# Query and key staging in four places, a negated mean in the norms, and new order tables

### What does this kernel compute?

```python
mod = (_silu(L0_c) @ L0_wmod).reshape(L0_c.shape[0], 6, 1, -1)
sa, ca, ga, sb, cb, gb = (mod[:, 0], ..., mod[:, 5])
ga = (2 * (ga >= 0) - 1) * jnp.maximum(jnp.abs(ga), 0.25)       # gb likewise
h = _layernorm(x, axis=-1) * (1 + ca) + sa
x = x + ga * _L0_attn_ref(h, ...)   # qkv = h @ w_qkv.T + b; causal softmax with ALiBi; @ w_out.T + b_out
h = _layernorm(x, axis=-1) * (1 + cb) + sb
x = x + gb * _L0_ffn_ref(h, ...)    # p = softmax(h @ gate_W.T); scale = count(p > 0.3) * p
                                    # sum over experts of scale * (h @ expert_W.T), then @ out_W.T
```

### What does the change do?

`qk_st` has four places instead of two, and `qk_hi` of tile n waits only for the store of the same tile of the batch before. In the norms GpSimd writes the negated mean into a new small tile, and the norm adds it where it subtracted the mean. All five order tables and CHAIN are new; the stores of queries and keys, the norms and the softmax's own DMAs stand in other places of their streams. The core of the diff:

```diff
-        qk_st = sb("qk_st", [P, 2, 2, S], F16)
+        qk_st = sb("qk_st", [P, 4, 2, S], F16)
...
-                if n >= 2:
-                    wait(act, f"qk_stored{n - 2}", (b + 1) * 32)
-                else:
-                    wait(act, f"qk_stored{n + 2}", b * 32)
-                nc.scalar.activation(qk_st[:, k, 0, :], ps[:, BANK["qk", n], :], ACT.Identity,
+                wait(act, f"qk_stored{n}", b * 32)
+                nc.scalar.activation(qk_st[:, n, 0, :], ps[:, BANK["qk", n], :], ACT.Identity,
...
                 q.tensor_scalar(ve[:], mv[:, :, 1], EPS, None, ALU.add).then_inc(s[ve_sem], 1)
-                wait(pool, ve_sem, b + 1)
+                q.tensor_scalar(nm[:], mv[:, :, 0], -1.0, None, ALU.mult).then_inc(s[ve_sem], 1)
+                wait(pool, ve_sem, (b + 1) * 2)
...
-                    q.tensor_scalar(xn[:, t, :], xt[:, t, :], mv[:, t, 0:1], rs[:, t:t + 1], ALU.subtract,
+                    q.tensor_scalar(xn[:, t, :], xt[:, t, :], nm[:, t:t + 1], rs[:, t:t + 1], ALU.add,
                                     ALU.mult).then_inc(s[xn_sem], 1)
...
 ACT_AT = {
-    ... 19: [("qk_hi", 2, 1), ("vst", 0, 1)],
+    ... 17: [("negm", 2, 0), ("qk_hi", 2, 1)], 19: [("vst", 0, 1)],
 POOL_AT = {
-    0: [("finish", 0, -3)], 2: [("norm_c", 0, -2), ("norm_a", 0, 2)], 7: [("spread", 2, 0)], 9: [("finish", 1, -3)],
-    10: [("hh_c", 0, -2)], 12: [("spread", 3, 0)], 18: [("hl_c", 0, -2)], 19: [("hh_c", 1, -2)],
-    23: [("hl_c", 1, -2), ("om", 0, -1)], 24: [("om", 1, -1)], 26: [("ol", 0, -1), ("ol", 1, -1)], 27: [("hh_a", 0, 2)],
+    4: [("spread", 0, 0), ("spread", 1, 0), ("spread", 2, 0)], 5: [("norm_c", 0, -2)], 11: [("spread", 3, 0)],
+    13: [("finish", 1, -3)], 15: [("hh_c", 0, -2), ("hl_c", 0, -2)], 19: [("hh_c", 1, -2)], 22: [("hl_c", 1, -2)],
+    23: [("norm_a", 0, 2)], 24: [("om", 0, -1), ("om", 1, -1)], 25: [("ol", 0, -1)], 27: [("ol", 1, -1)],
...
 SP_AT = {
-    1: [("load_ga", 0, -1)], 8: [("load_aug", 1, 0), ("store_ou", 3, -1)], 9: [("load_o", 0, -1)], 11: [("load_z", 0, -1)],
-    14: [("store_qk", 1, 1)], 16: [("load_c", 0, -1), ("store_qk", 0, 1)], 18: [("store_res", 0, -3)],
-    19: [("load_stack", 0, 1)], 20: [("load_aug", 2, 0), ("load_gb", 0, -2)], 21: [("store_rz", 0, -1), ("store_ou", 0, 0)],
+    1: [("store_ou", 2, -1)], 3: [("store_ou", 3, -1)], 5: [("load_ga", 0, -1)], 7: [("store_qk", 0, 1)],
+    9: [("load_z", 0, -1), ("load_gb", 0, -2)], 16: [("store_qk", 1, 1)],
+    18: [("load_o", 0, -1), ("store_rz", 0, -1), ("load_stack", 0, 1)], 19: [("load_aug", 2, 0)], 20: [("load_rz", 0, -1)],
...
```

More of the change, by code:

```diff
@@ L21 @@
 SLOTS = 16
[L27 to L30, removed]
+CHAIN = [("qk", 0, 1, (0, 1, 2)), ("qk", 1, 1, (3, 5, 6)), ("qk", 2, 1, (7, 8, 9)),
+         ("v", 0, 1, (11, 12, 13)), ("qk", 3, 1, (15, 16, 17)), ("v", 1, 1, (20, 22, 24)),
+         ("moe", 0, -2, (25, 26, 27)), ("moe", 1, -2, (29, 30, 31)), ("out", 0, -1, (34, 35, 36)),
+         ("out", 1, -1, (38, 39, 40)), ("moe", 2, -2, (41, 42, 43)), ("moe", 3, -2, (45, 46, 47))]
 BANK = {("pv", 0): 7, ("pv", 1): 7, ("pv", 2): 7, ("pv", 3): 7, ("mt", 0): 7, ("mt", 1): 7, ("mt", 2): 7,
@@ L35 @@
 PE_AT = {
[L36 to L40, removed]
[4 rows of a table added]
 }
 ACT_AT = {
-    3: [("negm", 1, 0)], 4: [("z0", 3, -3)], 6: [("qk_hi", 0, 1)], 9: [("ou", 3, -1)], 10: [("qk_hi", 1, 1)],
@@ L44 @@
[L44 to L47, removed]
+    3: [("negm", 1, 0)], 5: [("z0", 3, -3), ("ou", 3, -1)], 6: [("qk_hi", 0, 1)], 9: [("qk_hi", 1, 1)],
@@ L48 @@
+    12: [("hf_c", 0, -2)], 15: [("hf_c", 1, -2)], 17: [("negm", 2, 0), ("qk_hi", 2, 1)], 19: [("vst", 0, 1)],
+    20: [("ou", 0, 0)], 23: [("gate_exp", 0, -2)], 24: [("qk_hi", 3, 1)], 27: [("hf_a", 0, 2)], 29: [("negm", 3, 0)],
+    30: [("oh", 0, -1), ("oh", 1, -1)], 31: [("z0", 0, -2)], 32: [("vst", 1, 1)], 35: [("ou", 1, 0)], 38: [("z0", 1, -2)],
+    39: [("hf_a", 1, 2)], 42: [("negm", 0, 1)], 44: [("ou", 2, 0)], 47: [("z0", 2, -2)],
 }
 DVE_AT = {
-    0: [("zs", 2, -3), ("rmax", 1, 0)], 3: [("bn_c", 2, -2), ("bn_c", 3, -2)], 4: [("ag_c", 0, -2)],
@@ L51 @@
[L51 to L55, removed]
+    0: [("zs", 2, -3), ("rmax", 1, 0)], 3: [("bn_c", 2, -2), ("bn_c", 3, -2), ("ag_a", 0, 2)], 4: [("ag_c", 0, -2)],
@@ new lines @@
+    5: [("zs", 3, -3)], 9: [("qk_lo", 0, 1)], 12: [("qk_lo", 1, 1)], 15: [("rmax", 2, 0)], 17: [("invert", 0, -1)],
+    18: [("qk_lo", 2, 1)], 21: [("gate_max", 0, -2)], 24: [("gate_sum", 0, -2)], 25: [("rmax", 3, 0)],
+    26: [("qk_lo", 3, 1)], 30: [("gate_p", 0, -2), ("bn_a", 0, 3)], 31: [("gate_count", 0, -2), ("gate_scale", 0, -2)],
+    32: [("bn_a", 1, 3), ("zs", 0, -2)], 36: [("rmax", 0, 1)], 38: [("bn_a", 2, 3)], 39: [("zs", 1, -2)],
+    41: [("bn_a", 3, 3)], 42: [("ot", 0, -1)], 43: [("ot", 1, -1), ("bn_c", 0, -1)], 45: [("bn_c", 1, -1)],
@@ L56 @@
 }
 POOL_AT = {
-    0: [("finish", 0, -3)], 2: [("norm_c", 0, -2), ("norm_a", 0, 2)], 7: [("spread", 2, 0)], 9: [("finish", 1, -3)],
-    10: [("hh_c", 0, -2)], 12: [("spread", 3, 0)], 18: [("hl_c", 0, -2)], 19: [("hh_c", 1, -2)],
-    23: [("hl_c", 1, -2), ("om", 0, -1)], 24: [("om", 1, -1)], 26: [("ol", 0, -1), ("ol", 1, -1)], 27: [("hh_a", 0, 2)],
-    30: [("hl_a", 0, 2)], 31: [("xg", 0, -1)], 35: [("hh_a", 1, 2), ("spread", 0, 1)], 36: [("x1", 0, -1)],
-    40: [("hl_a", 1, 2), ("x1", 1, -1)], 47: [("spread", 1, 1)],
+    4: [("spread", 0, 0), ("spread", 1, 0), ("spread", 2, 0)], 5: [("norm_c", 0, -2)], 11: [("spread", 3, 0)],
@@ L63 @@
+    13: [("finish", 1, -3)], 15: [("hh_c", 0, -2), ("hl_c", 0, -2)], 19: [("hh_c", 1, -2)], 22: [("hl_c", 1, -2)],
+    23: [("norm_a", 0, 2)], 24: [("om", 0, -1), ("om", 1, -1)], 25: [("ol", 0, -1)], 27: [("ol", 1, -1)],
+    32: [("xg", 0, -1)], 33: [("hh_a", 0, 2)], 35: [("hl_a", 0, 2), ("x1", 0, -1)], 42: [("hh_a", 1, 2)],
+    43: [("hl_a", 1, 2)], 44: [("x1", 1, -1)], 46: [("finish", 0, -2)],
 }
 SP_AT = {
-    1: [("load_ga", 0, -1)], 8: [("load_aug", 1, 0), ("store_ou", 3, -1)], 9: [("load_o", 0, -1)], 11: [("load_z", 0, -1)],
@@ L66 @@
-    14: [("store_qk", 1, 1)], 16: [("load_c", 0, -1), ("store_qk", 0, 1)], 18: [("store_res", 0, -3)],
-    19: [("load_stack", 0, 1)], 20: [("load_aug", 2, 0), ("load_gb", 0, -2)], 21: [("store_rz", 0, -1), ("store_ou", 0, 0)],
-    22: [("load_a", 0, 3)], 23: [("load_rz", 0, -1), ("store_qk", 2, 1), ("load_stack", 1, 1)], 24: [("store_qk", 3, 1)],
-    31: [("load_aug", 3, 0)], 35: [("load_aug", 0, 1)], 36: [("load_stack", 2, 1)], 44: [("load_stack", 3, 1)],
-    45: [("store_ou", 1, 0)], 47: [("store_ou", 2, 0)],
+    1: [("store_ou", 2, -1)], 3: [("store_ou", 3, -1)], 5: [("load_ga", 0, -1)], 7: [("store_qk", 0, 1)],
@@ new lines @@
+    9: [("load_z", 0, -1), ("load_gb", 0, -2)], 16: [("store_qk", 1, 1)],
+    18: [("load_o", 0, -1), ("store_rz", 0, -1), ("load_stack", 0, 1)], 19: [("load_aug", 2, 0)], 20: [("load_rz", 0, -1)],
+    21: [("load_a", 0, 3)], 23: [("store_ou", 0, 0), ("load_stack", 1, 1)], 24: [("load_aug", 3, 0)],
+    25: [("load_c", 0, -1), ("store_qk", 2, 1)], 31: [("store_res", 0, -3), ("store_qk", 3, 1)], 32: [("store_ou", 1, 0)],
+    33: [("load_stack", 2, 1)], 39: [("load_aug", 0, 1), ("load_stack", 3, 1)], 42: [("load_aug", 1, 1)],
@@ L143, in build @@
         ve_a = sb("ve_a", [P, QT], F32)
+        nm_a = sb("nm_a", [P, QT], F32)
         rs_a = sb("rs_a", [P, QT], F32)
@@ L166, in build @@
         ve_c = sb("ve_c", [P, QT], F32)
+        nm_c = sb("nm_c", [P, QT], F32)
         rs_c = sb("rs_c", [P, QT], F32)
@@ L362, in store_qk @@
                 both = 1 - n % 2
-                sp.dma_start(qk_d[n % 2, n // 2, :, both:both + 2, :], qk_st[:, n % 2]).then_inc(
+                sp.dma_start(qk_d[n % 2, n // 2, :, both:both + 2, :], qk_st[:, n]).then_inc(
                     s[f"qk_stored{n}"], 16)
-                sp.dma_start(qk_d[n % 2, n // 2, :, 2 * (n % 2), :], qk_st[:, n % 2, 0]).then_inc(s[f"qk_stored{n}"], 16)
+                sp.dma_start(qk_d[n % 2, n // 2, :, 2 * (n % 2), :], qk_st[:, n, 0]).then_inc(s[f"qk_stored{n}"], 16)
             def load_stack(b, g):
@@ L856, in qk_lo @@
                 kk = n % 2
-                v.scalar_tensor_tensor(qk_st[:, kk, 1, :], ps[:, BANK["qk", n], :],
-                                       bqk[:, 2 * kk + n // 2:2 * kk + n // 2 + 1], qk_st[:, kk, 0, :], ALU.add,
+                v.scalar_tensor_tensor(qk_st[:, n, 1, :], ps[:, BANK["qk", n], :],
+                                       bqk[:, 2 * kk + n // 2:2 * kk + n // 2 + 1], qk_st[:, n, 0, :], ALU.add,
                                        ALU.subtract).then_inc(s["qk_lo"], 1)
@@ L1056, in _, with norm @@
             q = nc.gpsimd
-            def norm(b, xt, xn, mv, ve, rs, aggr, ve_sem, rs_sem, xn_sem, turned_sem):
+            def norm(b, xt, xn, mv, ve, nm, rs, aggr, ve_sem, rs_sem, xn_sem, turned_sem):
                 wait(pool, aggr, (b + 1) * QT)
                 q.tensor_scalar(ve[:], mv[:, :, 1], EPS, None, ALU.add).then_inc(s[ve_sem], 1)
```

(7 more changed lines are left out.)

### What does the profiler show before the change?

The page is one execution under the profiler, slowest core; times in us unless marked ns, Lnnn a source line. Parts: engine busy times, 40 slices in busy tenths (PEclk is TensorE's granted clock), DMA queues, the critical chain, the costliest instruction groups (busy, mean ns, idle before and its releaser), DMA issues. The chain is left out here.

```text
span 1785.4 us, 63491 instructions
## 1 busy us (share of the span) xinstructions
PE 1526.1 (85%) x25172; PEld 1092.0 (61%) x25172; DVE 1272.8 (71%) x2889; ACT 1137.5 (64%) x2338; POOL 1127.6 (63%) x1128
## 2 busy tenths in 40 slices
PE   6888888888988889898888889888888988888865
PEld 5556666666666656665666666666666666666542
DVE  4777777777777777677777777777777777777611
ACT  1367666666766666676666667666666666676631
POOL 4225566667666666766666676666667656674564
PEclk9789999999999999999999899999999989999876
DMA  5234445554445455344545444454554445555320
GB/s 169 63 119 126 136 144 152 166 147 126 125 137 153 149 160 155 119 125 137 145 151 166 140 133 129 140 158 141 157 164 122 127 122 156 146 148 152 103 77 27
DMA packets 197790, 241.54 MB, mean 135 GB/s; under 512 B 22286, under 2 KB 147670, under 8 KB 197494
## 3 DMA queue, kind: packets, MB, share of 16 engines
q1 hardware_dynamic: 197500, 237.48, 44.5%
HBM read 135.06 MB, written 101.81 MB: 133 GB/s over the span
## 5 line engine op out<-in xcount | busy, mean ns | idle before, releaser
L919 DVE TENSOR_REDUCE mxp<-ps 128x4 f32<-128x512 f32 (+1 forms) x1536 | 874.9, 597 | 199.6 <-PE ps L676 187.6
L748 ACT ACTIVATE prob<-ps 128x512 f32<-128x512 f32 (+1 forms) x1536 | 787.3, 525 | 251.6 <-PE ps L661 222.6
L661 PE MATMUL ps<-qs,kz 50*128 50x128 f16 (+2 forms) x3584 | 546.1, 251 | 24.1 <-DVE mxp L919 16.7
L676 PE MATMUL ps<-kz,qs 49*128 49x128 f16 (+1 forms) x4096 | 560.9, 243 | 5.3 <-DVE mxp L919 5.3
L661 PEld LDWEIGHTS ps<-qs,kz 50*128 50x128 f16 x3584 | 304.2, 98 | 125.8 <-ACT prob L748 66.8
L676 PEld LDWEIGHTS ps<-kz,qs 49*128 49x128 f16 x4096 | 340.3, 100 | 42.6 <-DVE mxp L919 7.9
L1101 POOL TENSOR_TENSOR om<-oc,rz 128x512 f32<-128x512 f32 x64 | 80.5, 1278 | 345.6 <-DMA rz<-rz_d 345.6
L656 PE MATMUL ps<-mk 64*128 64x256 bf16 x1024 | 208.5, 286 | 47.9 <-ACT prob L748 42.8
L575 PE MATMUL ps<-hh_a,wqkv_hi 64*128 64x512 f16 x512 | 159.4, 403 | 99.5 <-DVE qk_st L857 98.2
L722 PE MATMUL ps<-prob,va 128*32 128x384 f32 (+2 forms) x3072 | 237.7, 381 | 0.0
L672 PE MATMUL ps<-mk 64*128 64x256 bf16 x1024 | 212.8, 291 | 1.3 <-DVE mxp L919 1.3
(11 more groups left out here) (129 smaller groups left out, 3328.0 us busy)
## 6 DMA issues: line engine op xcount, KB each, us to landing
qk_d<-qk_st SPq DMA_DIRECT2D x128, 256.0 KB, 4.1
ou_d<-ou SPq DMA_DIRECT2D x128, 256.0 KB, 2.6
qs<-qk_d SPq DMA_DIRECT2D x256, 96.0 KB, 2.5
kz<-qk_d SPq DMA_DIRECT2D x256, 96.0 KB, 2.6
xa<-in_L_attn_x SPq DMA_DIRECT2D x32, 512.0 KB, 4.7
qk_d<-qk_st SPq DMA_DIRECT2D x128, 128.0 KB, 5.0
oc<-ou_d SPq DMA_DIRECT2D x32, 512.0 KB, 5.0
xc<-in_L_attn_x SPq DMA_DIRECT2D x32, 512.0 KB, 5.8
```

The costliest lines, as they stand in the source:

```text
L661: x_ = mm(bank[:, col:col + w * P], kz[rows, h // 2, kt * P:(kt + 1) * P], qs[rows, h // 2, qt * P:(qt + w) * P], start=(n > 0), stop=(n > ...
L676: x_ = mm(bank[:, col * P:(col + w) * P], qs[rows, h // 2, qt * P:(qt + 1) * P], kz[rows, h // 2, kt * P:(kt + w) * P], start=(n > 0), sto ...
L748: nc.scalar.activation(prob[:, h % 8, at:at + w], ps[:, ST[(3 * h + n) % 2], 0:w], ACT.Exp, scale=1.0 / FS).then_inc(s["exp_done"], 1)
L919: v.tensor_reduce(mxp[:, g % 2, at, first:first + apart * (BLOCKS[n] - 1) + 1:apart], bank.rearrange("p (m k) -> p m k", k=P), AX.X, ALU.m ...
```

### How long did it take before?

| What | Value |
|---|---|
| Time, median of 3 runs | 1781.59 us (1779.64 to 1783.86) |
| The profiled execution: its own time, its span | 1787.26 us, 1785.4 us |
| One pass, from one start of `norm_c` (843.38 us) to the next (894.88 us) | 51.50 us |
| Busy: PE, DVE, ACT, POOL | 85%, 71%, 64%, 63% of the span |
| PE busy from 200 to 1600 us | 1226.27 of 1400 us, granted clock 0.93 |
| DMA from 200 to 1600 us | share 0.48, 143 GB/s |

### What was predicted before the run?

TensorE was taken to bound the kernel, busy 1226 of 1400 us in the steady part, so only closing its gaps helps: 1781.6 - 98 (staging) - 15 (norm) + 20 (booked back) = about 1689 us, range 1650 to 1730 us.

### Did it help?

New time over old: 0.8807, so faster.

The kernel after takes 1570.1 us (median of 4 runs, 1561.51 to 1575.24) against 1781.95 us before: a ratio of 0.8807, with a 95% interval of 0.8766 to 0.8847.

What follows compares the result with a forecast made beforehand.

Steps and rivals of the forecast that it cites:

- the term of 98.2 us: Staging of query and key tiles: four places end TensorE's wait for the low-half eviction, saving 98.2 us, 3.2 us a pass.
- a source of new waits: SP's queue: new waits should appear where its stores and loads now stand close together; part of 20 us booked back.
- a blocked stack load: SP's new order blocks it behind `load_a`; row scores wait over 3.5 us in each of 32 passes, ending near 1800 us.
- 20 us against the gain: Booked back for the staying exponentials wait, new waits at SP's stores and loads, and a possibly lower TensorE clock.
- a lower clock for a denser TensorE: TensorE: once denser, it may be granted a clock below 0.93; part of the 20 us booked back.
- even odds that adding is quicker than subtracting: Norm tile: adding comes near 406 ns, removing most of TensorE's 34 us wait, or costs 0.3 us a pass; 15 us booked.
- a wait that the prediction feared: SP at `load_a`, waiting for the late `norm_a` and blocking a stack load behind it; the kernel would end near 1800 us.
- Moving `norm_a` later: GpSimd: idle over a third of the time, so this move should not reach TensorE.
- The wait for exponentials that was to stay at 42.8 us: TensorE's wait for exponentials, 42.8 us in all, was expected to remain after the change.

### Why the time fell by more than was predicted

The prediction was 1689 us with a range of 1650 to 1730 us; the kernel after takes 1570 us. It had the direction, and the wait that it named went, but the term of 98.2 us on which it rested was worth nothing by itself, so the direction came out right by another way than the one forecast; and the largest part of the gain was booked as a cost.

**The main cause is the new order of SP's DMA queue.** The kernel with everything new but SP's order takes 1766.1 us, a ratio of 0.9878 to before; with SP's order as well the ratio is 0.8807. From the other side, SP's new order and the new norm alone, with the old order on the four compute engines and two staging places, reach 1621.2 us, a ratio of 0.9063, while the new norm with four places in the old order gains nothing (1.0058). All new tables without the places and the new norm reach 1632.1 us, a ratio of 0.9118.

How the old order cost time is read from the traces. The store of the first query tile was issued 5.5 us after its data was complete, behind the load of the attention sums, for which SP waited 58.0 us in all, and four other DMAs. The first load of turned queries stood behind two waits that ended within 1 us of each other: for GpSimd's result ahead of `store_res` (162.2 us), and for the landing of that late store (32.2 us). Taking one away left the other. With the store moved early SP waited 196.0 us for the result. With four places and the new norm it waited for the result only 3 times instead of 31 (52.1 us), but 105.5 us for the landing. In a pass of either the load went out 16.21 and 17.33 us after the start of `norm_c`, close to the 16.52 us of before; with everything new it goes out at 12.52 us. The load of the reciprocal sums followed: 22.68 us before, 16.41 us now. GpSimd needs them for `om`, the normalised attention output, and ScalarE waits for `om` ahead of later exponentials: 65.0 us before, 150.4 us with everything new but SP's order, 15.8 us now. SP's longest wait, for the negated maxima, fell as well, from 406.1 to 173.1 us. No run moves one of these DMAs alone within the new order, so the share of each is not known.

The Trainium skill states in "DMA: Bandwidth & Descriptors", section "Anatomy of one DMA — SWDGE (gpsimd) path", that DMA engines do not wait on semaphores and that any such wait happens on the issuing sequencer before dispatch. The trace before agrees: in the pass shown, the query store whose data was complete at 848.72 us stood behind the load of the attention sums, which SP issued only at 850.49 us, when their store had landed.

**The step that failed: "With four places the high half waits only for a store one batch old, which is long done, so this chain goes: 98.2 us".** The chain goes, but the time stays. With the four places alone the kernel took 1780.5 us, a ratio of 1.001: the 98.2 us became 107.6 us of waiting for `hl_c`, the low half of the turned norm output, which GpSimd makes for the gate's matmuls. With GpSimd's chain shortened as well (places and new norm, 1796.9 us) the wait passed on to DMAs of SP and to exponentials. Several waits ended within a few microseconds of each other, in neighbouring gaps, and the wait table named only the last of them: counted from the start of `norm_c`, TensorE went on some 18 us later behind the staging wait, some 20 us later behind the wait for `hl_c`, and 20 to 23 us later behind the waits for SP's loads. Nor were the places needed: with the old two places the kernel after takes 1567.4 us, as with four, because the new order issues the store in time. In the old order, too, moving that one store early took the staging wait from 98.2 to 2.1 us with two places, and the time stayed within half a per cent (ratio 0.9956).

**SP's order was booked on the wrong side, which is the second step that failed.** The prediction took it as a source of new waits and of a blocked stack load (the load of turned queries and keys), and put 20 us against the gain for that and the clock; with everything else new, that order is worth the step from 1766.1 to 1570.1 us. The stack load is earlier, at 12.52 us from the start of `norm_c` instead of 16.52 us.

**The clock went the other way.** The prediction feared a lower clock for a denser TensorE. The granted clock rose from 0.93 to 1.00 (200 to 1400 us). Behind the staging wait in the pass shown of the kernel before, TensorE worked for some 6 us at about half clock, and with the four places alone such a stretch stood behind the wait for `hl_c`. By the busy shares, 2.0 of the 6.5 us that a pass lost are the same matmuls at a higher clock. That is worked out and not isolated, as no run changed the clock alone. The Trainium skill states in "TensorE: Matmul & The Clock Gate", section "Part 1: The HAM clock gate", that the clock follows how busy the array was recently, with 1.2 GHz as the idle state. The traces agree with it, with 0.50 behind the waits shown of the kernel before, and 1.00 in the pass shown of the kernel after.

**The norm was priced too low.** The prediction gave even odds that adding is quicker than subtracting, and booked 15 us. A tile takes 555 ns instead of 1222 ns, and the old norm put back in the kernel after makes it 1620.7 us, so the new one is worth about 50 us there. TensorE waits 52.4 us for `xn_c`, the output of `norm_c`, with the old norm and 8.3 us with the new one. SP, too, waits 46.3 us for the late `norm_a` at `load_a` with the old norm in the new order, a wait that the prediction feared and that is absent from the steady part of the kernel after. In the old order of the tables the new norm showed nothing: with it and four places the ratio was 1.0058.

**What held.** Moving `norm_a` later did not make TensorE wait, and TensorE does bound the pass: its busy share rose from 88% to 96% in the steady part. The wait for exponentials that was to stay at 42.8 us fell to 24.1 us.

What stays open: SP's new order with the old norm and the other old tables was not tried, so its worth entirely alone is not known, nor which of its moves carries it. The order on the compute engines is worth the step from 0.9063 to 0.8807 on top of it, about 2.8%; which of its moves carry that was not taken apart.

### What carries over to other kernels?

A wait table shows the wait that ended last, and taking it away is worth its time only down to the wait that would have ended next; look for that one in the same place of the pass before booking the total. The same holds for the waits of a DMA queue. When loads and stores share one in-order queue, compare the time at which a DMA's data was ready with the time at which it was issued: a gap of several microseconds (5.5 us here) points at the queue's order. More buffers did not repair it here, and neither did moving that one store. Count a TensorE wait that lowers the granted clock twice, once as idle time and once as the slow stretch behind it, but only if the wait really goes.

### What was not expected of the hardware?

GpSimd takes 1222 ns for a `tensor_scalar` of 128x256 float32 that subtracts and multiplies by per-partition scalars, and 555 ns with an add in place of the subtract. The first scalar then also comes from another tile (a contiguous one instead of every second element), and no run parts the two.

A wait of 2.8 us of TensorE was followed by about 6 us at a granted clock near 0.5. Shorter waits went both ways. In the kernel after with the old norm, TensorE waits 1.3 us for `xn_c` in each pass: in one pass the slices from 488 to 494 us behind it show 0.89, 0.50 and 0.75, in another those from 628 to 634 us stay at 1.00.
